# Attention scores of two heads as two 64-row tiles instead of stacked 128-row operands

**Profile.** One profiled execution on the slowest core, in us unless ns is written; L12 is line 12 of the kernel. 1 busy time (PEld: TensorE's weight loads), 2 busy tenths in 40 slices (PEclk: granted clock), 3 DMA queues, 4 the chain that ended last, 5 costly groups with the idle time before them and its releaser, 6 DMA issues. The chain is left out here.

```text
span 3044.2 us, 52504 instructions
## 1 busy us (share of the span) xinstructions
PE 2825.1 (93%) x17305; PEld 2318.3 (76%) x17305; DVE 2072.7 (68%) x4604; ACT 1682.7 (55%) x3921; POOL 550.5 (18%) x456
## 2 busy tenths in 40 slices
PE   6999999969999999999999999999999999789998
PEld 5888888856777777777777777777777777589997
DVE  6555555457877777787877777777777787554442
ACT  3444444336666666666666666666666666554442
POOL 3211122020102021010110111202101021223332
PEclk9999999989999999999999999999999999999999
DMA  4212222044544445454454454545445444443431
GB/s 158 69 69 76 71 79 71 29 109 99 114 103 111 111 110 118 108 112 108 109 114 107 110 113 103 116 111 110 111 103 114 108 110 109 103 117 72 111 71 20
DMA packets 162830, 301.87 MB, mean 99 GB/s; under 512 B 31279, under 2 KB 86848, under 8 KB 162702
## 3 DMA queue, kind: packets, MB, share of 16 engines
q1 hardware_dynamic: 141422, 281.62, 36.3%
q0 software_dynamic: 21280, 18.89, 4.3%
HBM read 60.23 MB, written 39.06 MB: 33 GB/s over the span
## 5 line engine op out<-in xcount | busy, mean ns | idle before, releaser
L1074 DVE TENSOR_REDUCE a_nmax<-a_s_ps 128x2 f32<-128x1024 f32 x512 | 623.0, 1217 | 220.8 <-PE a_s_ps L982 201.6
L1182 ACT ACTIVATE a_probs<-a_s_ps,a_nmax 128x128 f32<-128x128 f32 (+3 forms) x1024 | 529.6, 525 | 163.0 <-DVE a_s_ps L1082 150.9
L981 PE MATMUL a_s_ps<-a_k_stack,a_q_stack 128*128 128x512 f32 x1024 | 430.4, 420 | 135.6 <-DMA a_k_stack<-a_k_halves 103.6
L1097 DVE TENSOR_SCALAR a_probs<-a_probs,a_rden 128x128 f32<-128x128 f32 (+3 forms) x1024 | 407.4, 440 | 9.2
L982 PE MATMUL a_s_ps<-a_k_stack,a_q_stack 128*128 128x512 f32 x1024 | 404.8, 395 | 0.0
L981 PEld LDWEIGHTS a_s_ps<-a_k_stack,a_q_stack 128*128 128x128 f32 x1024 | 193.7, 189 | 268.2 <-DMA a_k_stack<-a_k_halves 103.5
L1269 POOL TENSOR_TENSOR a_ao<-a_ao,a_part 128x512 f32<-128x512 f32 x96 | 127.5, 1328 | 1333.9 <-ACT a_part L1166 1333.9
L992 PE MATMUL a_pt_ps<-ident,a_probs 128*128 128x128 f32 x2560 | 364.5, 273 | 3.0 <-ACT a_pT L1192 2.9
L992 PEld LDWEIGHTS a_pt_ps<-ident,a_probs 128*128 128x128 f32 x2560 | 311.3, 141 | 73.5 <-issue 4.7
L1192 ACT COPY a_pT<-a_pt_ps 128x256 f32<-128x256 f32 (+3 forms) x256 | 177.4, 693 | 201.8 <-PE a_pt_ps L992 201.8
L960 PE MATMUL a_pj_ps<-a_x_hi,a_w_hi 128*128 128x512 f32 x512 | 226.9, 443 | 14.6 <-DVE a_x_lo L1056 10.2
(11 more groups left out here) (163 smaller groups left out, 6730.5 us busy)
## 6 DMA issues: line engine op xcount, KB each, us to landing
a_k_stack<-a_k_halves SPq DMA_DIRECT2D x512, 256.0 KB
a_q_stack<-a_q_halves SPq DMA_DIRECT2D x512, 128.0 KB
pT<-in_L_ffn_W SPq DMA_DIRECT2D x14, 1024.0 KB, 6.5
n_x<-in_L_attn_x SPq DMA_DIRECT2D x16, 512.0 KB, 6.4
n_base<-in_L_attn_x SPq DMA_DIRECT2D x16, 512.0 KB, 4.3
xnT_dram<-n_xnT SPq DMA_DIRECT2D x16, 512.0 KB, 5.5
h_dram<-n_h SPq DMA_DIRECT2D x16, 512.0 KB, 5.1
out<-n_base SPq DMA_DIRECT2D x16, 512.0 KB, 2.9
```

The lines of the kernel that those rows point to most:

```text
L981: nc.tensor.matmul(s_ps[:, u % S_RING, h, :], lhsT, k_st[:, p % 2, h, 0, :], start=True, stop=False)
L1074: nc.vector.tensor_reduce(nmax[:, u % P_RING, :], s_ps[:, u % S_RING], AX_X, ALU.max, negate=True)\
L1097: last = nc.vector.tensor_scalar(pr, pr, rden[:, u % P_RING, h:h + 1], None, ALU.mult)
L1182: last = nc.scalar.activation(probs[:, u % P_RING, h, 0:n], s_ps[:, u % S_RING, h, 0:n], ACT.Exp, bias=nmax[:, u % P_RING, h:h + 1], accum ...
```

**Timings so far.**

- time, median of 3 runs: 3045.94 us (3041.99 to 3049.96)
- span of the profiled execution: 3044.2 us
- TensorE matmul busy: 2825.1 us, 93%
- VectorE busy: 2072.7 us, 68%
- ScalarE busy: 1682.7 us, 55%
- score matmuls (L981 and L982): 2 x 1024, 430.4 and 404.8 us
- DMA queue of the stacks and loads (q1): 281.62 MB, 36.3% of 16 engines
- DMA into the stacks of K, of Q: 512 of 256 KB, 512 of 128 KB

**Reference program.**

```python
def layer(x):
    xn = layernorm(x)
    return x + attn(xn) + ffn(xn)          # ffn: 7 routed experts (top 2) and a shared one

def attn(x, Wq, Wkv, Wo, bo):              # x: (16, 512, 256), 16 heads, Dh = 64
    q = heads(x @ Wq)
    k, v = heads(x @ Wkv)
    s = einsum('bhid,bhjd->bhij', q * Dh ** -0.5, k)
    gm = max(s, axis=-1)                   # over the whole row, before the mask
    p = where(causal_mask, 0, exp(s - gm))
    out = einsum('bhij,bhjd->bhid', p, v) / (sum(p, axis=-1) + 1e-8)
    return merge_heads(out) @ Wo + bo
```

**Modification.** Q and K are kept as evacuated, in two slots by the parity of the pair. The scores of a head are three accumulating matmuls with 64 rows (hi·hi, hi·lo, lo·hi) instead of two with 128; the two heads use rows 0 to 63 and 64 to 127 of the array in turn, and write to different banks. The stacks, their DMAs and their semaphores go; TensorE waits for the evacuation itself, and ScalarE waits for the scores of two pairs before where it waited for the stacks.

```diff
-        nat = {m: sb(f"a_{m}_halves", [P, 2, N], F32R) for m in "qk"}
-        q_st = sb("a_q_stack", [P, 2, 2, N], F32R)
-        k_st = sb("a_k_stack", [P, 2, 2, 2, N], F32R)
+        q_nat, k_nat = (sb(f"a_{m}_halves", [P, 2, 2, N], F32R) for m in "qk")
+        nat = {"q": q_nat, "k": k_nat}
...
+        def heads_split(b, p):
+            if known(b):
+                n = b * PAIRS + p
+                return AHEAD.index(("k", n, 0)) + 1 if n < 2 else uses_before(*divmod((n - 2) * NB + 3, UNITS)) + 1
+            return uses_before(b, (p - 2) * NB + 3) + 1
...
                 if qb == 0:
-                    pe.wait_ge(stacked[p % 2], b * (STACKS * PAIRS // 2) + STACKS * (p // 2 + 1))
-                for h in range(2):
-                    lhsT = q_st[:, p % 2, h, qb * P:(qb + 1) * P]
-                    nc.tensor.matmul(s_ps[:, u % S_RING, h, :], lhsT, k_st[:, p % 2, h, 0, :], start=True, stop=False)
-                    last = nc.tensor.matmul(s_ps[:, u % S_RING, h, :], lhsT, k_st[:, p % 2, h, 1, :], start=False, stop=True)
+                    pe.wait_ge(pj_evac, heads_split(b, p))
+                s = p % 2
+
+                for n, (hq, hk) in enumerate(((0, 0), (0, 1), (1, 0))):
+                    for h in range(2):
+                        rows = slice(h * DH, (h + 1) * DH)
+                        last = nc.tensor.matmul(s_ps[:, u % S_RING, h, :], q_nat[rows, s, hq, qb * P:(qb + 1) * P],
+                                                k_nat[rows, s, hk, :], start=n == 0, stop=n == 2)
                 last.then_inc(s_done, 1)
...
-                    if stack_before is not None:
-                        act.wait_ge(*stack_before)
-                    nc.scalar.activation(nat[kind][:, 0, :], pj_ps[:], ACT.Copy, scale=SCALE if kind == "q" else 1.0)\
+                    if b is not None:
+                        act.wait_ge(s_done, b * UNITS + NB * (which - 1))
+                    nc.scalar.activation(nat[kind][:, which % 2, 0, :], pj_ps[:], ACT.Copy, scale=SCALE if kind == "q" else 1.0)\
                         .then_inc(hi_done, 1)
...
-            def stack_q(par):
-                for h in range(2):
-                    for part in range(2):
-                        sp.dma_start(raw(q_st[HALF[part], par, h, :]), raw(nat["q"][HALF[h], part, :])).then_inc(stacked[par], 16)
-            def stack_k(par):
-                for h in range(2):
-                    for to in range(2):
-                        sp.dma_start(raw(k_st[HALF[to], par, h]), raw(nat["k"][HALF[h]])).then_inc(stacked[par], 16)
...
-                    sp.wait_ge(pj_evac, uses_before(b, u) + 1)
-                    stack_q(p % 2)
-                    sp.wait_ge(pj_evac, uses_before(b, u) + 2)
-                    stack_k(p % 2)
```

More of the change, by code:

```diff
@@ L814, in phase_attention @@
     S_RING, P_RING = 2, 4
-    STACKS = 16 * 8
     with ExitStack() as cx:
@@ L869, in phase_attention @@
         hi_done = sem("a_hi_done")
-        stacked = [sem("a_stacked0"), sem("a_stacked1")]
         s_done = sem("a_s_done")
@@ L1062, in low @@
                     return
-                hi, lo = nat[kind][:, 0, :], nat[kind][:, 1, :]
+                hi, lo = nat[kind][:, which % 2, 0, :], nat[kind][:, which % 2, 1, :]
                 dve.wait_ge(hi_done, highs + 1)
@@ L1157, in split_x, with high @@
                 nc.scalar.copy(x_hi[:], x_sb[:]).then_inc(xhi_done, 1)
-            def high(piece, used, stack_before, b):
+            def high(piece, used, b):
                 kind, which, half = piece
@@ L1209, in _ @@
                     weights_high(2 if n == 0 else 3)
-                high(piece, n, (stacked[0], STACKS) if piece[1] == 1 and piece[0] in "qk" else None, None)
+                high(piece, n, None)
                 if n == FIRST_SCORES:
@@ L1222, in batch @@
                     if has_piece(b, u):
-                        high(piece_at(u), uses_before(b, u),
-                             (stacked[(p + 1) % 2], b * (STACKS * PAIRS // 2) + STACKS * ((p + 1) // 2 + 1)), b)
+                        high(piece_at(u), uses_before(b, u), b)
                     if has_unit(b, u + S_RING):
@@ L1308, in one @@
                 return t[b] if isinstance(b, int) else t[bass.ds(b, 1)].rearrange("o p j d -> (o p) j d")
-            def raw(t):
-                return t.bitcast(F32)
-            HALF = (slice(0, DH), slice(DH, P))
-            def stack_q(par):
-                for h in range(2):
-                    for part in range(2):
-                        sp.dma_start(raw(q_st[HALF[part], par, h, :]), raw(nat["q"][HALF[h], part, :])).then_inc(stacked[par], 16)
-            def stack_k(par):
-                for h in range(2):
-                    for to in range(2):
-                        sp.dma_start(raw(k_st[HALF[to], par, h]), raw(nat["k"][HALF[h]])).then_inc(stacked[par], 16)
[L1327 to L1331, removed]
             def batch(b, steps):
```

**Estimate beforehand.** TensorE was taken as the attention phase's limit (busy 1515.00 of 1620.00 us). Regaining 75 to 100 us of K wait, with scores 40 us less to 15 more, gave about 100 us less: 2945 us, range 2870 to 3030.

**After the run.** The edit saved 4.5% of the run time.

The change makes the kernel faster: 2912.16 us, median of 4 runs (2911.54 to 2913.01), against 3047.95 us for the kernel before in the same runs. The ratio is 0.9554, with a 95% interval from 0.9540 to 0.9568, or about 136 us. The two profiled executions differ by 3044.2 - 2911.4 = 132.8 us.

What follows compares the result with a forecast made beforehand.

Steps and rivals of the forecast that it cites:

- The wait for K: TensorE idle before a pair's first score matmul, waiting for stacked K: 75 to 100 of 103.6 us regained.
- The waits on the softmax: TensorE idle time in attention: the rest of the 103.6 us K wait should turn into waits on the softmax.
- The scores: TensorE's score matmuls in attention: alone near even, 40 us less to 15 us more.
- three steps instead of four: Score matmuls per unit: six overlapping 64-row matmuls take 0.70 us instead of 0.93, 118 us less over 512 units.
- changes of tile shape: TensorE around the scores: about 1.5 more a unit at 0.10 to 0.17 us give back 77 to 130 us.
- The other side: Scores' row tiles do not overlap: six steps take 1.40 us, 240 us more, so 3180 us; chance of slower 0.15.

**Why the prediction was right in direction and range, and where a term missed.**

**The main cause.** The change takes TensorE's idle time away, not its work. The idle time before the score matmuls fell from 135.6 to 8.4 us, 127 of the 133 us between the two profiled executions; 103.6 us of it was the wait for the stacked K. That it is not the tile shape was shown with 128-row scores read straight from the evacuated halves (each result mixing both heads), with no stacks and no DMAs: 2907.85 us, where the change gives 2912.16 and the kernel before about 3048.

**The wait for K: right, but counted too low.** The prediction counted 75 to 100 of the 103.6 us as regained and let the rest turn into waits on the softmax. All of it was regained. Projecting and stacking K a unit ahead of Q in the old kernel, with all the traffic kept, left 10.2 us of the wait for the stacks and took 2958.44 us: the transfer of K's 1 MB a pair had come last before the scores. All the transfers fit; K's had started too late.

**The waits on the softmax: the step that failed.** The prediction let part of the wait for K come back as waits on the softmax. They did not grow; TensorE's wait for the exponentials fell from 32.0 to 8.3 us. In the kernel before, 28.1 of the 32.0 us stand at 13 boundaries of the batches, one wait each, where VectorE sits idle for nothing that the profile shows. In the kernel before (timeline of VectorE: start us, us, instruction, idle before):

```profile
1170.05 0.17 DVE L1087 TENSOR_SCALAR a_den<-a_den 128x2 f32<-128x2 f32 x1 [3.25 <-issue]
...
1292.85 0.17 DVE L1087 TENSOR_SCALAR a_den<-a_den 128x2 f32<-128x2 f32 x1 [2.38 <-issue]
```

After the change, at such a boundary:

```profile
1243.90 0.17 DVE L1095 TENSOR_SCALAR a_den<-a_den 128x2 f32<-128x2 f32 x1 [1.35 <-issue]
```

Over the kernel this idle time was 35.1 us before and 15.3 after. The group before:

```profile
L1087 DVE TENSOR_SCALAR a_den<-a_den 128x2 f32<-128x2 f32 x512 | 101.5, 198 | 35.7 <-issue 35.1 <-ACT a_probs L1182 0.7
```

TensorE resumed 1.90 us after this instruction's start at each of the 13 boundaries before the change, and 1.82 us after it at each of the 13 after it, so what VectorE lost there TensorE waited for. With the eight stacking DMAs a pair issued again in the changed kernel, and awaited by TensorE in nothing, VectorE's idle time there was 34.6 us, TensorE's wait for the exponentials rose from 8.3 to 28.3, and the time to 2942.46 us. So these 20 us belonged to the DMA traffic, and the prediction had no term for them. With them and the whole of the wait for K the idle time regained is 127 us, 40 us more than the middle of the predicted 75 to 100. TensorE's busy time fell by 5.9 us, where the middle of the forecast for the scores was about 13 us less. Together these are the 33 us between the predicted 2945 us and the measured 2912.

**The scores: near even, as forecast.** The prediction set a gain of 118 us from three steps instead of four against 77 to 130 us for more changes of tile shape, so 40 us less to 15 us more. With the 128-row scores read straight from the halves TensorE was busy 2810.2 us, with the row tiles 2819.2: the row tiles cost 9 us more. Counted from each matmul's start to the next one's, the scores themselves take 42 us less than there, the transposes behind them 29 us more, and the last steps of the projections ahead of them 23 us more. With the 118 us of the forecast that makes 118 - 42 + 29 + 23, about 128 us for the changes of shape, an estimate, at the top of what was forecast. In one stretch a unit's scores take 0.89 us to the start of the transposes, where they took 0.93, or 1.00 behind the values. The step into them from a projection is 0.32 us instead of 0.23. The Trainium skill, in "TensorEngine Tiling (Array Packing)", Key Properties, states that changing the tiling mode drains TensorE; the 0.32 us step agrees. A pair lasts 14.43 us in this stretch, and lasted 14.44 without its wait.

**The other side.** It was that the row tiles do not overlap, priced at 3180 us. With both heads forced into rows 0 to 63 the kernel took 3253.19 us, a unit's scores 1.60 us where the prediction had 1.40, as its price counted no change of tile shape: the risk was real and its condition was not met.

**What the prediction did not see: the clock.** With the traffic in the changed kernel TensorE was also busy 9.5 us more (2828.7 against 2819.2 with the same matmuls). Its granted clock fell to 0.50 (1.2 instead of 2.4 GHz) for a few us behind 7 of the 13 boundaries, and there two units took 8.3 us instead of 6.75; without the traffic it fell behind none. In the kernel before it fell behind 5 of them.

**What stays open.** Why VectorE's instruction comes later at a boundary with the traffic, and which idle time brings the clock down: in the kernel before it fell behind a wait of 1.81 us, and not behind the longest, 2.68 us.

**What to carry to other kernels.**

An operand rearranged by DMA makes its consumer wait for all that the transfer overruns: read what ends the wait before the consumer, and see whether an earlier start would do before changing the arithmetic. When a layout step goes, count what its traffic cost elsewhere too; here that was 20 us at the loop's boundaries and, through the clock, some 10 us on TensorE, though TensorE waited for none of these transfers. Here the passes of two heads in two row tiles ran at the price of one head's, and the changes of tile shape took back what that saved.

**What the runs showed that was not expected.**

Two 64-row tiles overlap although the program has them apart. With the three passes of one head ahead of the three of the other, the six matmuls of a unit span 0.97 us, as in turn (0.97), against 1.67 with all six in one tile, and the kernel took 2912.87 us. If matmuls started strictly in the order of the program, at most one pass of the second head could lie beside the last of the first, five steps of 0.23 us or more. In the trace the six start in three pairs, 0.01 us apart within a pair. It does not tell which record belongs to which head, but with all six in one tile they started 0.22 us apart or more. The Trainium skill, in "TensorE: Matmul & The Clock Gate", Part 3, states that matmuls are never reordered and start and end in program order; here the measurement says otherwise for two row tiles.

At a batch boundary VectorE's instructions came 1 to 2 us later with the stacks in flight. Of the kernel before, the DMA queues in the stretch from 1288 to 1293 us, around the 2.38 us gap (packets, MB, share of 16 engines):

```profile
q1 hardware_dynamic: 335, 1.11, 99.0%
q14 instruction: 1, 0.01, 0.4%
```

And of the changed kernel from 1240 to 1244 us, around the gap of 1.35 us:

```profile
q14 instruction: 1, 0.01, 0.5%
```

In both stretches one packet of the instruction queue is moved, before among transfers that fill the engines, after alone. That this packet is what VectorE waits for is likely: at all 13 boundaries, before the change and after it, such a packet ends 1.3 to 1.8 us ahead of the late instruction. But no run here isolates it; that the traffic causes the longer gap is shown.
